# Reordering the masks, the gates and the opening of a fused recurrence and feed-forward kernel

### What does this kernel compute?

```python
k = k / jnp.maximum(jnp.linalg.norm(k, axis=-1, keepdims=True), EPS)
k_bar = k.mean(axis=-1)
gamma = jax.nn.sigmoid(W_gamma * k_bar + b_gamma)
lam = jax.nn.sigmoid(W_lambda * k_bar + b_lambda)
rho = (1.0 - lam) * gamma
...
S = r * S + (1.0 - r) * jnp.einsum('bhv,bhk->bhvk', v_t, k_t)
y_t = jnp.einsum('bhv,bhvk->bhk', q_t, S)
...
return jnp.einsum('btd,ed->bte', out, Wo)
```

```python
h = layernorm(x, ln1_w, ln1_b)
h = bitlinear(h, w1, b1)
h = jax.nn.gelu(h, approximate=False)
h = layernorm(h, ln2_w, ln2_b)
out = bitlinear(h, w2, b2)
```

### What was edited?

It moves work within the lists of GpSimd, TensorE, VectorE and ScalarE; nothing is added or dropped. (1) GpSimd masks one tile in each slot, last in the slot; before, odd slots masked two (one right after the output norm's power, one at the end) and even slots none. (2) In the loop, ScalarE does `gate_log` ahead of the input norm `ln_in_c`, and VectorE puts the first of the slot's clipped tiles ahead of `gate_lr`. (3) In the opening, TensorE does the fourth K projection ahead of `gates(0)`, GpSimd masks tiles 0 and 1 ahead of the seventh input's power, and ScalarE and VectorE run their gates, unloads and weight work in another order.

```diff
--- before.py
+++ after.py
@@ -516,10 +516,11 @@
                                    base=0, channel_multiplier=-1), mask_done)
 
         q.wait_ge(vec_const, 1)
-        for c in range(7):
+        for c in range(6):
             pow_in(c)
         mask(0)
         mask(1)
+        pow_in(6)
         for c in range(NTT + 1):
             if c == NTT - 1:
 
@@ -536,11 +537,9 @@
             if c >= 1:
                 q.wait_ge(v_out, c)
                 L.done(q.tensor_tensor(smo[:, 1:2], smo[:, 0:1], mhalf[:], ALU.pow), r_out)
-            if c % 2 and c + 1 < NTT:
-                mask(c + 1)
             if c + 7 < NTT:
                 pow_in(c + 7)
-            if c % 2 and c + 2 < NTT:
+            if c + 2 < NTT:
                 mask(c + 2)
 
         for c in range(NTT + 2):
@@ -699,10 +698,10 @@
         in_transposes(3)
         tb += 1
         k_proj(2)
+        k_proj(3)
         gates(0)
         in_transposes(4)
         tb += 1
-        k_proj(3)
         for pc in range(4):
             qv_proj(0, pc)
             qn += 1
@@ -1115,17 +1114,19 @@
         ln_in_a(5)
         unload_xT(4)
         ln_in_b(5)
+        k_reduce(3)
+        gate_max(1)
         centre_w(24)
         centre_w(25)
-        k_reduce(3)
-        gate_max(1)
+        gate_z(1)
+        gate_lr(1)
         unload_xT(5)
-        gate_z(1)
-        ln_in_a(6)
-        gate_lr(1)
-        ln_in_b(6)
         centre_w(26)
         centre_w(27)
+        ln_in_a(6)
+        ln_in_b(6)
+        for n in range(28, 32):
+            centre_w(n)
         for c in range(NTT + 1):
             p, i = c // 2, c % 2
             gating = c < NTT and i == 0 and p + 1 < NP
@@ -1158,9 +1159,6 @@
                 shrink_state(c)
             for n in clip_mid.get(c, []):
                 quant_tile(n)
-            if c == 0:
-                for n in range(28, 32):
-                    centre_w(n)
             if c + 6 < NTT:
                 unload_xT(c + 6)
             if c < NTT:
@@ -1175,9 +1173,11 @@
                 gate_z(p + 2)
             if c + 7 < NTT:
                 ln_in_b(c + 7)
+            for n in clip_end.get(c, [])[:1]:
+                quant_tile(n)
             if nextgate:
                 gate_lr(p + 2)
-            for n in clip_end.get(c, []):
+            for n in clip_end.get(c, [])[1:]:
                 quant_tile(n)
             for n in sum_at.get(c, []):
                 if summed_by_vector(n):
@@ -1333,29 +1333,32 @@
         unload_k(1)
         cast_w(19)
         gate_norm(0)
+        unload_k(2)
         cast_w(21)
+        gate_log(0)
         ln_in_c(4)
-        gate_log(0)
         gate_rho(0)
         cast_w(23)
         gate_end(0)
-        unload_k(2)
+        unload_qv(0, 0)
+        unload_k(3)
+        for pc in range(1, 4):
+            unload_qv(0, pc)
         ln_in_c(5)
-        cast_centred(24)
-        cast_centred(25)
-        unload_k(3)
-        for pc in range(4):
-            unload_qv(0, pc)
+        unload_qv(0, 4)
+        unload_qv(0, 5)
         gate_norm(1)
         gate_log(1)
-        ln_in_c(6)
+        cast_centred(24)
+        unload_qv(0, 6)
         gate_rho(1)
-        for pc in range(4, 8):
-            unload_qv(0, pc)
+        cast_centred(25)
+        unload_qv(0, 7)
+        decay(0, 0)
+        decay(0, 1)
         cast_centred(26)
         cast_centred(27)
-        decay(0, 0)
-        decay(0, 1)
+        ln_in_c(6)
         for c in range(NTT + 1):
             p, i = c // 2, c % 2
             last = p + 1 >= NP
@@ -1391,10 +1394,10 @@
                     unload_qv(p + 1, 4 * i + 3)
             if i == 1 and c + 4 < NTT:
                 gate_norm(p + 2)
+            if i == 1 and c + 4 < NTT:
+                gate_log(p + 2)
             if c + 7 < NTT:
                 ln_in_c(c + 7)
-            if i == 1 and c + 4 < NTT:
-                gate_log(p + 2)
             for n in sums[:1]:
                 sum_tile(n)
             if i == 1 and c + 4 < NTT:
```

### What did one profiled run look like?

How to read it: one execution, slowest core, us unless ns; L and a number is a source line. 1 busy time by engine, 2 the same in 40 slices (tenths; PEclk the granted TensorE clock), 3 DMA queues, 4 the chain that set the end, 5 groups by cost and what they waited for, 6 DMA issues and landing times.

```text
span 1898.7 us, 33501 instructions; the slowest of 8 cores (1883.9 to 1898.7 us)
## 1 busy us (share of the span) xinstructions
PE 1654.7 (87%) x11058; PEld 906.6 (48%) x11058; DVE 1393.3 (73%) x2250; ACT 1027.1 (54%) x1812; POOL 154.8 (8%) x201
## 2 busy tenths in 40 slices
PE   2678888888777787645999999999999999999997
PEld 1455556554444554422445454444444545444443
DVE  4567677777888887734777777777777777777774
ACT  3467787776766767503444444444444444444442
POOL 0110111111111111100000000000000000000000
PEclk9899899998898999767999999999999999999998
DMA  9758898887887777893010101010101010101000
GB/s 291 244 168 242 259 279 278 271 263 212 233 226 225 216 215 223 214 231 121 23 40 29 40 28 38 30 41 28 45 23 45 23 45 23 45 23 45 23 23 23
DMA packets 76345, 241.90 MB, mean 127 GB/s; under 512 B 8720, under 2 KB 26256, under 8 KB 71696
## 3 DMA queue, kind: packets, MB, share of 16 engines
q1 hardware_dynamic: 75456, 236.09, 40.4%
q0 software_dynamic: 720, 3.67, 1.5%
HBM read 200.93 MB, written 42.47 MB: 128 GB/s over the span
## 4 chain that ended last, share of the span: by engine, by line
PE 56%; DVE 14%; DMA 10%; ACT 8%; issue 7%; SPq 2%; POOL 2%; DVEq 1%; ACTq 0%; POOLq 0%
PE F L787 23%; PE F1a L769 11%; PE F1b L769 11%; ACT s_E L1297 3%; DMA s_E<-lts 3%; DMA qw2s<-s_wqo 2%; DMA pts<-s_ltp 2%; PE TPb L751 2%; PE TPa L751 2%; POOL s_E L515 1%; DVE s_ksm L876 1%; PE F1a L773 1%; PE F1b L773 1%; PE KO L688 1%; DVE s_wst L976 1%
## 5 line engine op out<-in xcount | busy, mean ns | idle before, releaser
L787 PE MATMUL F<-s_w2r,s_qhfm 128*128 128x512 fp8e4 x2048 | 463.3, 379 | 0.5 <-ACT s_qhfm L1412 0.5
L787 PEld LDWEIGHTS F<-s_w2r,s_qhfm 128*128 128x128 bf16 x2048 | 195.2, 98 | 213.2 <-issue 1.8
L769 PE MATMUL F1a<-s_w1r,s_qxfm 128*128 128x512 fp8e4 x1024 | 246.8, 385 | 3.1 <-ACT s_qxfm L1412 3.1
L769 PE MATMUL F1b<-s_w1r,s_qxfm 128*128 128x512 fp8e4 x1024 | 241.9, 379 | 0.0
L688 PE MATMUL KO<-s_wo,s_Yfm 128*128 128x512 bf16 x512 | 141.8, 440 | 51.1 <-DVE s_ksm L876 47.5
L1297 ACT ACTIVATE s_E<-s_E,s_ebias 128x128 f32<-128x128 f32 x512 | 156.0, 388 | 41.8 <-POOL s_E L515 41.8
L1422 ACT ACTIVATE s_gel<-F1a,s_c1col 128x1024 f16<-128x1024 f32 x64 | 71.1, 1110 | 198.8 <-PE F1a L773 198.8
L769 PEld LDWEIGHTS F1a<-s_w1r,s_qxfm 128*128 128x128 bf16 x1024 | 101.2, 99 | 127.7 <-issue 10.2
L769 PEld LDWEIGHTS F1b<-s_w1r,s_qxfm 128*128 128x128 bf16 x1024 | 98.9, 98 | 113.5
L586 PE MATMUL KO<-s_wk,s_xnT 128*128 128x512 bf16 x480 | 133.3, 441 | 21.8 <-DVE s_xres L849 16.5
L984 DVE TENSOR_REDUCE s_sm<-s_gel 128x1 f32<-128x4096 f16 x32 | 141.4, 4420 | 3.8 <-DVE s_gel L1043 0.5
(11 more groups left out here) (172 smaller groups left out, 2662.4 us busy)
## 6 DMA issues: line engine op xcount, KB each, us to landing
s_E<-lts SPq DMA_DIRECT2D x32, 1024.0 KB, 8.7
s_wst<-w1T SPq DMA_DIRECT2D x64, 512.0 KB, 10.0
s_wst<-w2T SPq DMA_DIRECT2D x64, 512.0 KB, 9.3
s_xin<-x SPq DMA_DIRECT2D x32, 512.0 KB, 9.2
s_Pb<-pts SPq DMA_DIRECT2D x64, 256.0 KB, 10.2
s_xres<-x SPq DMA_DIRECT2D x32, 512.0 KB, 10.1
x2s<-s_xres SPq DMA_DIRECT2D x32, 512.0 KB, 8.6
s_xq<-x2s SPq DMA_DIRECT2D x32, 512.0 KB, 4.1
```

The lines of the kernel that those rows point to most:

```text
L769: i = e.matmul(F1[n % 2][:, half * 512:(half + 1) * 512], qxfm[c % 2][:, kc * 128:(kc + 1) * 128], w1r[:, lo:lo + 512], start=(kc == 0), s ...
L787: i = e.matmul(F2[:, eh * 512:(eh + 1) * 512], qhfm[:, kc * 128:(kc + 1) * 128], w2r[:, kc * D + eh * 512:kc * D + (eh + 1) * 512], start= ...
```

### What were the times without the change?

| | before |
|---|---|
| median (3 runs) | 1898.47 us |
| profiled execution | 1900.4 us |
| its span on the slowest core (core 1) | 1898.7 us |
| TensorE busy | 1654.7 us (87%) |
| VectorE busy | 1393.3 us (73%) |
| ScalarE busy | 1027.1 us (54%) |
| GpSimd busy | 154.8 us (8%) |
| chain that ended last: TensorE / VectorE / DMA / ScalarE / GpSimd | 56 / 14 / 10 / 8 / 2% |

### What did the forecast say?

Stage two, about half the span, was taken as TensorE-bound and untouched, the rounding slots as paced by VectorE. Gains of 20, 4 and 8 us sum to 32 us, 1866 us; it said 1869 us, range 1850 to 1893 us.

### Faster or slower?

Run time went down by 1.8%.

The kernel after takes 1867.9 us (median of 5 runs) against 1902.3 us for the kernel before, timed beside it in 5 runs. The ratio is 0.982 (95% interval 0.981 to 0.984), so 34 us less.

The account below looks back on a forecast made before the run.

Parts of the forecast that it names:

- gave 3 back: Whole kernel: freed waits often meet the next one, so 1869 us was forecast instead of the summed 1866 us.
- The rounding slots, 20 us at 2.5 us a pair: Slots with rounding, paced by VectorE's list: freed waits less stalls beside masks, 2.5 us a pair, 8 pairs, 20 us.
- 2.57 us of wait before `lr`: Rounding slots: VectorE's wait before `gate_lr`, to be filled by the order of the logarithms and the clipped tile.
- waits behind the late mask: Rounding slots, once a pair: ScalarE stands 3.72 us before its exponentials, VectorE later 1.11 us before the K reduction.
- 1.7 us for a stall: Rounding slots: a VectorE norm-factor instruction beside the even mask takes 1.88 us instead of 0.16, costing 1.7 us.
- The slots with sums, 4 us: Slots with sums: earlier logarithms give about 1.3 us, K comes about 0.6 us later a pair; net 4 us over seven pairs.
- The opening, 8 us: Ahead of slot 0: fourth K and early unloads take most of 16 us of TensorE waits; weights still centred, so 8 us.
- The other side, 1920 us: Slower case: power held 3.2 us in seven sum-slot pairs (22 us), rounding stalls 14 us, freed waits reappear; about 1920 us.

### Why was the prediction right, and which term was mis-sized?

The forecast was 1869 us (1850 to 1893), and the kernel took 1867.9. The main causes of the measured 34 us are two, of like size. The new opening brings the first slot 15 us forward: alone it took 0.9912 of the time before, about 17 us, and the lead was still 14 us at the last slot. The logarithms ahead of ScalarE's input norm, with one clipped tile ahead of `lr`, take away a wait of 2.2 to 2.6 us on VectorE once a pair: alone they took 0.9920 of the time, about 15 us. The masks in the loop alone gave 0.9986 (0.9952 to 1.002), nothing that can be measured; together with the logarithms and the clipped tile (0.9894) they add some 5 us in slots 25 to 29.

That the two numbers meet within 1 us is partly luck. The forecast took 29.5 us off 1898.5, the median then known; the measured 34 us came off 1902.3. The forecast summed 20, 4 and 8 us and gave 3 back, since freed waits often meet the next one. In the profiled executions, by the start of the output norm's power in each slot, the three parts gave about 17, 7 and 15 us (39 us together, against 34 us timed), and nothing had to be given back.

**The rounding slots, 20 us at 2.5 us a pair: right in size, but not by the terms it was made of.** The forecast added 2.57 us of wait before `lr` and part of the waits behind the late mask, and took off 1.7 us for a stall. From slot 14 to slot 25 (median of the cores, five gate computations) the kernel went from 275.3 to 263.4 us, 2.4 us a pair. With logarithms and clipped tile alone the stretch took 263.0 us, with the masks alone 276.0 us. So in this stretch the wait before `lr` was everything, and the masks' gain and their stalls cancelled: on core 1 the new masks alone took 11.8 us of waits off VectorE and added 10 us to its busy time (233.08 us, against 222.93 us with the old masks). The 2.57 us was the longest of the waits before `lr`: on core 1 four others were 2.2 us and the last two 1.03 us, and the rounding slots hold seven gate computations and not eight pairs' worth, 13.5 us together. The rest of the 17 us came in slots 25 to 29, where masks and logarithms helped each other, which the forecast did not have. The stall itself came as forecast: 1.87 us for an instruction that takes 0.16, to the end of the mask; with the masks alone it stood five times in the stretch. In the kernel before, the late mask did not hurt in this way. Its timeline, the mask and a VectorE instruction under it:

```profile
580.73 2.00 POOL L515 TENSOR_SCALAR_AFFINE_SELECT s_E<-s_E 128x2048 f32<-128x2048 f32 x1
581.37 1.27 DVE L849 SCALAR_TENSOR_TENSOR s_xres<-KO,s_smo,s_xres 128x1024 f32<-128x1024 f32 x1
```

The residual add read the matmul accumulator (PSUM) and one tensor of the on-chip memory SBUF, and took its usual 1.27 us with the mask running. The Trainium skill, page "SBUF — State Buffer", section "SBUF: two separate sides", says that VectorE and GpSimd share one pair of ports, exclusively and for a whole instruction, and that VectorE needs the pair in a 2-port mode or, against a GpSimd instruction that reads that memory, with two inputs there. The trace agrees: the stalled instruction (1.87 us) has both inputs there and ended with the mask; the residual add (1.27 us) has one tensor there.

**The slots with sums, 4 us: right in kind, loosely measured.** Earlier logarithms were to give 1.3 us a pair, and the output norm's power, behind a mask that waits for its DMA, was to cost 0.6. Both waits are in the trace (2.04 us of idle VectorE before a residual add behind the mask; 0.96 us left before `lr` of 2.2), and the stretch went from 280.9 to 273.9 us. But the cores differ there by 6 to 7 us within one execution of either kernel, and neither loop edit alone moved the stretch clear of that (282.9 us with the masks alone, 279.0 us with logarithms and clipped tile alone).

**The opening, 8 us: too small by 7; this is the term that was mis-sized.** The forecast found 16 us of waits on TensorE (5.99, 4.74, 5.30) and cut them to 8, because the output projection's weights still have to land and be centred before slot 0. The centring did come to stand ahead of the first scores, but it was no new cost: before, the same four tiles were centred inside slot 0. Kernel before, core 1: ScalarE's first exponentials, VectorE's first scores, then the first and the last of the instructions that centre four tiles inside slot 0:

```profile
94.42 7.10 ACT L1297 ACTIVATE s_E<-s_E,s_ebias 128x128 f32<-128x128 f32 x24
...
99.29 1.29 DVE L927 TENSOR_TENSOR s_Ab<-AY,s_E 128x512 bf16<-128x512 f32 x2 [11.73 <-ACT s_E L1297]
...
103.21 1.22 DVE L867 TENSOR_REDUCE s_absacc<-s_wst 128x1 f32<-128x1024 f32 x1
...
108.82 0.15 DVE L869 TENSOR_SCALAR s_absacc<-s_absacc 128x1 f32<-128x1 f32 x1
```

VectorE stood 11.73 us before the first scores (99.29), waiting for the exponentials of chunk 0, the first 16 of the 24 at 94.42, and then spent 5.8 us of slot 0 (103.21 to 108.97) on centring. In the kernel after, ScalarE is through with those 16 at 83.38, about 16 us earlier, with the unloads and logarithms in its list no longer behind instructions that wait. Now VectorE's own list is the last to be ready: an input norm and the four centrings keep it until 91.62, and the first scores start at 91.75 without a wait. The scores come 7.5 us earlier, near the 8 us forecast. What the centring takes there it gives back in slot 0: from the first scores to slot 1's output norm it was 25.05 us and is 19.12 us. 7.5 and 5.9 make the 13.5 us (rounded) by which slot 1 comes earlier on that core. So the forecast took the centring off the gain, though the path held it before as well. This is read from the two traces; no run has the new opening without the moved centring.

The forecast also named the fourth K projection, put into TensorE's 5.99 us wait, as part of that gain. Moved alone it gave nothing (ratio 1.0007): TensorE then waited 10.30 us in place of 4.74 for the accumulator bank that ScalarE frees. The traces show ScalarE's list as what held the opening, with input norms and weight tiles that wait for VectorE ahead of the unloads that TensorE needed; which of its moves was worth how much was not tried.

**The other side, 1920 us.** The forecast's way to a slower kernel was a power held by 3.2 us in seven pairs, stalls of 14 us, and freed waits that reappear elsewhere. The held power and the stalls both came, but the stalls were paid by waits that the same masks removed, and the gains before `lr` and in the opening didn't reappear as new waits.

### What carries over to other kernels?

On engines that run fixed lists, look for an instruction that waits for another engine while others behind it are ready and wanted: here lists in which input norms and weight tiles stood ahead of unloads and logarithms cost some 15 us in the opening and as much in the loop (of the opening, only the whole was timed). Filling a gap on the engine that waits is worth nothing when the next bank comes from another engine's list, so follow what ends the next wait as well: with TensorE's wait of 5.99 us filled, its next wait grew by 5.56 us. Work that only moves along the path costs nothing at its new place, so don't take it off a gain. And when moving work of GpSimd, look at what VectorE does at the new place: a mask of 2.00 us cost VectorE 1.7 us there and nothing at the old place, which ate up the waits that the move removed.

### What did the runs show of the hardware?

Nothing unexpected. The stall of VectorE beside a mask was in the trace before the change, at other places; worth noting is how it appears, as busy time. On core 1 VectorE's busy time of the whole span rose from 1393.3 to 1406.2 us though no work was added, so a busy share alone would have read the stalls as work.
